# Mixing products of an attention unit issued in two phases of sixteen instead of four phases of eight

**Profile.** How to read it: one execution, slowest core, us unless ns; L and a number is a source line. 1 busy time by engine, 2 the same in 40 slices (tenths; PEclk the granted TensorE clock), 3 DMA queues, 4 the chain that set the end, 5 groups by cost and what they waited for, 6 DMA issues and landing times. The chain is left out here.

```text
span 2630.1 us, 37292 instructions
## 1 busy us (share of the span) xinstructions
PE 2543.1 (97%) x13307; PEld 1290.8 (49%) x13307; DVE 2065.4 (79%) x3215; ACT 1682.2 (64%) x3060; POOL 1170.3 (44%) x382
## 2 busy tenths in 40 slices
PE   7999999999999999999999999999999999998886
PEld 4545455454445545545454545445534445544454
DVE  7988888898888988889889889888474546567257
ACT  5777777777777777777777777777201134344466
POOL 4565565566556656656555655556420100100100
PEclk9999999999999999999999999999999999999898
DMA  4000000000000000000000000000100000000000
GB/s 113 9 13 9 13 9 9 13 5 13 13 9 9 9 13 9 9 13 9 13 13 9 13 13 9 13 9 1 28 1 1 0 1 1 5 5 5 5 5 13
DMA packets 106651, 30.47 MB, mean 12 GB/s; under 512 B 96166, under 2 KB 97254, under 8 KB 106470
## 3 DMA queue, kind: packets, MB, share of 16 engines
q1 hardware_dynamic: 106470, 28.08, 5.3%
HBM read 25.70 MB, written 2.36 MB: 11 GB/s over the span
## 5 line engine op out<-in xcount | busy, mean ns | idle before, releaser
L679 POOL TENSOR_SCALAR st_floor_l<-st_tiles 128x1024 bf16<-128x1024 f32 x288 | 1045.5, 3630 | 743.8 <-DVE st_tiles L437 743.8
L564 ACT ACTIVATE turned<-st_turn 128x512 f32<-128x512 f32 x1152 | 595.4, 603 | 408.0 <-PE st_turn L337 408.0
L437 DVE TENSOR_TENSOR st_tiles<-st_S,graph 128x1024 f32<-128x1024 f32 x576 | 680.6, 1214 | 192.4 <-PE st_S L327 192.4
L557 ACT ACTIVATE st_tiles<-st_tiles,st_neg_max 128x1024 f32<-128x1024 f32 x576 | 661.3, 1161 | 25.6 <-DVE st_neg_max L450 25.6
L337 PEld LDWEIGHTS st_turn<-ident,st_tiles 128*128 128x128 f32 x4608 | 493.5, 141 | 256.1 <-issue 151.7
L337 PE MATMUL st_turn<-ident,st_tiles 128*128 128x128 f32 x4608 | 578.2, 279 | 4.4 <-ACT st_tiles L557 4.0
L327 PE MATMUL st_S<-st_x_t,st_q 64*128 64x512 f32 x2048 | 509.6, 616 | 4.9 <-DVE st_tiles L437 2.7
L360 PE MATMUL st_mix<-turned,x_cur 128*64 128x512 f32 x2048 | 492.9, 602 | 0.0
L450 DVE CUSTOM_DVE_ANT_0 st_tiles<-st_tiles,st_floor_l 128x1024 f32<-128x1024 f32 x288 | 351.6, 1221 | 0.0
L450 DVE CUSTOM_DVE_ANT_0 st_tiles<-st_tiles,st_floor_e 128x1024 f32<-128x1024 f32 x288 | 351.2, 1219 | 0.0
L360 PEld LDWEIGHTS st_mix<-turned,x_cur 128*64 128x64 f32 x2048 | 129.4, 136 | 318.8 <-issue 318.5
(11 more groups left out here) (176 smaller groups left out, 2108.8 us busy)
## 6 DMA issues: line engine op xcount, KB each, us to landing
st_scale<-st_scratch SPq DMA_DIRECT2D x128, 128.0 KB, 3.6
graph<-in_adj SPq DMA_DIRECT2D x8, 512.0 KB, 9.2
x_cur<-in_x SPq DMA_DIRECT2D x8, 256.0 KB, 4.8
out<-x_cur SPq DMA_DIRECT2D x7, 256.0 KB, 2.6
la_w<-in_L_gnn_weight SPq DMA_DIRECT2D x6, 256.0 KB, 4.3
st_scratch<-st_row_inv SPq DMA_DIRECT2D x64, 4.0 KB
st_head_w<-in_L_gnn_Wh SPq DMA_DIRECT2D x2, 256.0 KB, 4.1
st_out_w<-in_L_gnn_W_out SPq DMA_DIRECT2D x1, 256.0 KB, 10.9
```

Source lines behind the costliest of these rows:

```text
L437: dve.tensor_tensor(tiles[:, t % RING, :], S[:, slot, :], k["graph"][:, i, :], ALU.mult).then_inc(taken[slot], 1)
L557: act.activation(tiles[:, t % RING, :], tiles[:, t % RING, :], ACT.Exp, bias=neg_max[:, u % 4, i:i + 1], scale=-1.0, accum_out=row_sum[:, ...
L564: act.activation(weights_t[:, u % 2, g * TPH:(g + 1) * TPH, at(0, i, P)], bank.rearrange("p (t n) -> p t n", t=TPH), ACT.Copy).then_inc(fr ...
L679: pool.tensor_scalar(floor_l[:, p % 2, :], tiles[:, late(p) % RING, :], 0.0, NEG_HEADS, ALU.is_equal, ALU.mult).then_inc(floor_l_in, 1)
```

**Starting point.**

| | before |
|---|---|
| median of 3 runs | 2634.97 us (2630.49 to 2635.28) |
| profiled execution, its own time / its span | 2631.91 us / 2630.1 us |
| TensorE busy (matmuls) | 2543.1 us, 97% of the span |
| VectorE busy | 2065.4 us, 79% |
| ScalarE busy | 1682.2 us, 64% |
| GpSimd busy | 1170.3 us, 44% |
| mean granted clock of TensorE | 0.986 |
| mixing matmuls | first at 52.1 us, last at 1855.5 us |

**Computes.**

```python
def gat_layer(x, graph, W, b):
    h = x @ W
    s = jnp.einsum('bnd,bmd->bnm', h, h) * graph
    s = jnp.where(s == 0.0, NEG_INF, s)
    a = jax.nn.softmax(s, axis=2)
    return jnp.einsum('bnm,bmd->bnd', a, h) + b
heads = jax.vmap(lambda W, b: gat_layer(flow_x, graph, W, b))(Wh, bh)   # 8 heads of 128
cat = jnp.moveaxis(heads, 0, 2).reshape(B, N, H * D)
x = jax.nn.leaky_relu(cat, negative_slope=0.01)
out = gat_layer(x, graph, W_out, b_out)                                  # 64 wide
return jax.nn.leaky_relu(out, negative_slope=0.01)
```

**Change tried.**

`mix_part` named, for each step, one quarter of a unit's mixing (four products, recorded as eight matmuls). `mix_parts` names two quarters in the third step of the unit behind and in the first step of the unit after that, and none in the other two steps. The first phase thus holds quarters 0 and 1, the second quarters 2 and 3; quarters 1 and 3 are issued one step earlier than before. What is multiplied, the banks and the other engines' lists are the same.

```diff
-    def mix_part(p):
+    def mix_parts(p):
         u, j = (p - 2) // STEPS_IN - 1, (p - 2) % STEPS_IN
-        return (u, j) if kind(u) else (None, None)
+        return [(u, j + n) for n in range(2)] if kind(u) and j % 2 == 0 else []
...
             for p in range(END):
-                u, part = mix_part(p)
-                if u is not None:
+                for u, part in mix_parts(p):
                     mixing(u, part)
                 for t in (late(p - 2), early(p - 1)):
                     if 0 <= t < 2 * TOTAL:
```

**Estimate beforehand.** TensorE was taken to set the pace, without gaps between phases. Losses of 46 us in second steps and 20 us, counted from 32, in fourth steps made 66 us and a forecast of 2700 us, range 2665 to 2737.

**Effect.** Slower: a run takes 3.3% more time than it did.

| | before | after |
|---|---|---|
| median | 2635.12 us (2630.49 to 2635.5, 4 runs) | 2720.61 us (2718.42 to 2724.14, 4 runs) |
| ratio | | 1.0331, 95% interval 1.0319 to 1.0342 |
| span of the profiled execution | 2630.1 us | 2718.8 us |
| TensorE busy | 2543.1 us, 97% | 2570.6 us, 95% |
| VectorE / ScalarE busy | 2065.4 / 1682.2 us | 2062.8 / 1676.5 us |

A forecast was written before the change was run, and what follows sets the result against it.

The forecast's parts named there:

- The second step's lower bound: Second step of a unit: falls from 5.7 to 4.66 us, the score buffer's loop; loses 0.82 us in some 56 units, 46 us.
- the price of a moved quarter: Each step that takes in a second mixing quarter on TensorE was to grow by 1.87 us.
- The fourth step: Turns wait for head projection banks that ScalarE empties: 5.2 instead of 6.58 us, a loss of 32 us in 64 units.
- The discount to 20: The 32 us loss of the steps waiting on head projection banks, counted by some 20 us because ScalarE's list might shift.
- The rival: TensorE stays full, waits fall in VectorE's slack, merged phases save changeovers: about 2633 us; within 0.2% was given 0.05.

**Why the prediction came out right, and what it mis-sized.**

The forecast was 2700 us with a range of 2665 to 2737, and slower; the kernel took 2720.61 us. The main cause is that a mixing quarter moved out of a step leaves a step that can't shrink by what the other one grows, because it is then held by a wait that the quarter had hidden: the second step of a unit by the one score buffer, the fourth by the PSUM banks that ScalarE empties of the head projection. TensorE was full before the change (busy in all of the 1764.0 us from 62 to 1826), so the lengthened steps cost their full growth. By the starts of the scores (start of one step's scores to the start of the next) a lengthened step grew by 1.72 us, the second step shrank by 1.04 in its common form and the fourth by 1.21: 240.4 us paid, 155.8 given back.

**The second step's lower bound, predicted as 4.66 us from the loop through the single score buffer: right.** It measured 4.67 us in 55 units. The loop is 2.06 us from scores to products, 2.36 of products, and 0.25 to the next scores. It is shown as the cause: with one of the two products halved, this step fell to 4.20 us, and the other steps of the heads stayed. The loss here was worked out as 46 us and was 40 (120.3 paid in the 70 first steps, 79.8 given back in the 70 second ones), because the price of a moved quarter, below, was taken too high.

**The fourth step, predicted as 5.2 us from the banks of the head projection: right in its mechanism, too low in what was counted.** In one unit of the kernel after, ScalarE did empty the second bank 4.23 us after the scores' start (1041.31 + 1.29 less 1038.37), the very number that had been taken from the trace of before. The next scores followed 1.14 us later, where 0.98 had been counted (a copy and a quarter of the turns), and the step measured 5.37 us. With ScalarE's copy cut to a quarter of its columns it fell to 4.85. The term was worked out as 32 us and then counted by 20, out of doubt whether ScalarE's list would shift; the 4.23 us didn't. In the 64 units of heads the loss was 33 us (64 times 1.72 paid, 76.9 given back). That the 32 came so near is luck: the step stayed 0.17 us above the 5.2 us forecast (11 us in 64 units), and the quarter cost 0.15 less than taken (10 us). The discount to 20 makes 13 of the 20 us by which the forecast fell short.

**Left out: the units behind an output attention.** In their fourth step VectorE, not ScalarE, reads the same banks, and late; the step stays at 7.00 us (7.05 before), so nearly nothing is given back and the full 1.72 us is lost. With a sixth quarter, at the end of the stream, this makes another 11 us of the shortfall; the second step, counted 6 us too high, takes some of it back. No run isolates this wait; the waits of TensorE in the kernel after name it (the row `DVE y`), with 1.6 us as the longest of one:

```profile
PE st_turn L337 <- ACT st_cat L590: 17.4, 64, 0.3
PE st_S L327 <- ACT turned L563: 15.0, 36, 0.8
...
PE st_turn L337 <- DVE y L484: 9.8, 6, 1.6
PE st_S L327 <- DVE st_tiles L436: 9.5, 18, 2.7
```

The columns are the total us, the times and the longest. The second line names ScalarE's copies as what the scores waited for. In a second step of the trace the scores started 0.25 us after VectorE's products, and halving a product moved them, so the releaser that the view names is not the one that held them.

**The price of a moved quarter, taken as 1.87 us: too high.** That is the distance from the start of a phase of eight to the next phase. A step that took in a second quarter grew by 1.72 us: within a phase the weight loads come in twos every 0.43 us (1047.00, 1047.43 and 1047.86 in one phase of the kernel after), which makes 1.72 for eight. The other 0.15 us falls once in a phase; that it is the changeover between kinds of matmul is a reading that no run tests. Over the 120 quarters that the forecast counted it charged some 18 us too much, which hid most of the 22 that it missed in the fourth step's last 0.17 us and behind the output attentions.

**The rival, a full TensorE and a time of 2633 us: wrong.** The time rose by 85 us. VectorE did have slack on average (79% busy before, 76% after), but a loop through one buffer has none to lend: the score of the next pair can't start ahead of the products of this one.

Merging only the quarters whose merge empties the second step cost 47 us and only those that empty the fourth 46; in the steps that each merge touches that is 39.7 and 44.2 us, so the two causes are independent. With the early product halved and the copy narrowed, the changed kernel took 2665.79 us and the kernel before 2633.81, the same as without the cuts: the waits cost time only where the quarter has left. Of the 32 us that remain, 16 are lost in the second steps, which by the trace the exponents of the early tile hold at 4.20 us, and 10 behind output attentions and at the end of the stream; the other 6 are not accounted for. The fourth steps of heads, at 4.84 us, give back all that was paid.

The Trainium skill says in "Perfetto Trace Analysis", Optimization Strategy, that the same gap again and again on the engine that should be full can mean that there is too little SBUF or PSUM for the next tile. This trace agrees: 5.36 to 5.39 us in 64 steps, with four turns and then a wait for one of three banks.

**What to carry to other kernels.**

Work that fills an in-order engine also hides the waits behind it; before it is moved out of a step, take from the trace the longest chain that must pass within that step (buffer loop, bank release, late input) and give the step that as its floor, for averages of busy time don't show it. A filler that is spread evenly over the steps is worth more than the changeovers that a merge saves: here the 0.15 us that a merge saved stood against the 0.66 to 0.83 us of a quarter's 1.87 that the emptied step did not give back. When a term has been worked out from measured rows, a discount for doubt belongs in the range and not in the sum.

**What was not expected of the hardware.**

Only part of the waits shows as idle time of TensorE. From the page before to the page after, its idle time grew from 87.0 to 148.2 us, and the same 13,307 matmuls were recorded with 27.5 us more busy time (2570.6 against 2543.1 us). A matmul's record is longer than the distance to the next one (a turn reads 0.28 us on average, and sixteen of them fill 2.00 us), so a short wait between two of them stays covered. In a second step of the kernel after, the weight loads wait 0.27 us for an exponent, while the sixteen turns read 2.27 us without a break:

```profile
1054.03 2.27 PE L337 MATMUL st_turn<-ident,st_tiles 128*128 128x128 f32 x16
...
1055.16 0.91 PEld L337 LDWEIGHTS st_turn<-ident,st_tiles 128*128 128x128 f32 x8 [0.27 <-ACT st_tiles L556]
```

The Trainium skill says in "Perfetto Trace Analysis", at its head, that matmul busy time is a bad measure of how close a kernel is to its limit, because matmuls are pipelined; the trace agrees, with 97% busy before and 95% after for a loss of 3.3%. The distances between the starts of the scores add up to 84.6 us of that loss.
